# Exchange of 32 x 32 squares in whole 3 KB runs, with two buffers and a new order on three engines

### What is the reference?

```python
h = jnp.maximum(_layernorm(x, axis=-1), 0.0)                    # x: 6144 x 128
anchor_adj = jnp.einsum('md,de,ne->mn', h, weight, input)       # 6144 x 6144
scores = jnp.where(adj > 0, anchor_adj, NEG_PAD)
atten = jax.nn.softmax(scores / TEMPERATURE, axis=1)
return x + atten @ input
```

### What does the change do?

Before, an exchange DMA wrote three runs of 1 KB for each of its 32 partitions; now it writes one run of 3 KB, and the readers `hi_e` and `lo_e` pick their columns with another stride, so each part of them needs columns of all four quads. `squares` has a second buffer, in the space of the raw nodes, so a tile's squares wait for the exchange of two tiles before. `exp_e(t+1, 0)` goes ahead of `hi_p(t, 2)` and `hi_e(t, 0)` on ScalarE, and `exp_e(t+1, 1)` ahead of `hi_e(t, 1)`. On VectorE the first squares stand ahead of `mask(t+2, 2)`, the second ones ahead of `mask(t+2, 3)`, and a mask from chunk 3 on waits for all six `lo_e` of two tiles before. GpSimd converts the second third of the adjacency one step earlier and does no conversion between its `lo_e`. Three of the four quads of the exchange are issued ahead of `turn_d(t+1, 1)`, before it was two.

```diff
...
     H_TENSOR = 3
-    V_LOW = 2
     HEAD = 3
     TAIL = 5
...
         pT_lo = sb("pT_lo", [P, BANKS, TURN], fp16)
         split = sb("split", [P, D_TURNS, 2, TURN], fp16)
         pT_dma = sb("pT_dma", [P, D_TURNS, 2 * PER_TURN, P], fp16)
-        squares = sb("squares", [P, QUADS, E_TURNS * PER_TURN, QUAD], fp32)
+        squares_own = sb("squares_own", [P, QUADS, E_TURNS * PER_TURN, QUAD], fp32)
         hT = sb("hT", [P, 2, 2, P], fp16)
         h_centred = sb("h_centred", [P, 2, D], fp32)
         h = sb("h", [P, 2, D], fp32)
...
                                          for i in range(4)]
-        pT_e = [nodes_raw[:, i * PART:(i + 1) * PART, :].rearrange("q b d -> q (b d)").bitcast(fp16) for i in (0, V_LOW)]
+        freed = nodes_raw[:, 0:2 * PART, :].rearrange("q b d -> q (b d)")
+        squares = [squares_own, freed.rearrange("q (b k i) -> q b k i", b=QUADS, i=QUAD)]
+        pT_e = [nodes_raw[:, i * PART:(i + 1) * PART, :].rearrange("q b d -> q (b d)").bitcast(fp16) for i in range(2, PARTS)]
         ps_s = [pb(f"ps_s{i}", [P, SCORE], fp32) for i in range(2)]
         ps_t = [pb(f"ps_t{i}", [P, TURN], fp32) for i in range(BANKS)]
...
             return slice(turn * TURN, (turn + turns) * TURN)
-        def e_region(s, c):
-            return probs[:, s, columns(E_FIRST + E_PART * c, E_PART)].rearrange("q (a k i) -> q a k i", a=QUADS, i=QUAD)
+        def exchanged_part(s, first, turns):
+            part = probs[:, s, columns(E_FIRST, E_TURNS)].rearrange("q (a k i) -> q a k i", a=QUADS, i=QUAD)
+            return part[:, :, first * PER_TURN:(first + turns) * PER_TURN, :]
+        def e_halves(half, first, turns):
+            return half[:, first * TURN:(first + turns) * TURN].rearrange("q (k a i) -> q a k i", a=QUADS, i=QUAD)
         def exchanges(u, s):
...
                 for a in quads:
                     for b in range(QUADS):
-                        to = probs[b * QUAD:(b + 1) * QUAD, s, columns(E_FIRST, E_TURNS)]
-                        sp.dma_start(to.rearrange("j (c a x) -> j c a x", a=QUADS, c=E_PARTS)[:, :, a, :],
-                                     squares[a * QUAD:(a + 1) * QUAD, b, :, :].rearrange("j (c k) i -> j c (k i)", c=E_PARTS))\
+                        first = E_FIRST * TURN + a * (E_COLS // QUADS)
+                        sp.dma_start(probs[b * QUAD:(b + 1) * QUAD, s, first:first + E_COLS // QUADS],
+                                     squares[s][a * QUAD:(a + 1) * QUAD, b, :, :].rearrange("j k i -> j (k i)"))\
                             .then_inc(exchanged[s], 16)
             def exchange_ready(u):
...
                         .then_inc(hT_in[nxt], 16)
                 if has(at, 1):
                     exchange_ready(t + 1)
-                    exchange(nxt, range(0, 2))
+                    exchange(nxt, range(0, 3))
                     turn_d(t + 1, 1)
-                    exchange(nxt, range(2, QUADS))
+                    exchange(nxt, range(3, QUADS))
                     if at != 0:
                         sp.wait_ge(fin_done, t)
                     sp.dma_start(x_res[:, nxt, :], x_v[t + 1]).then_inc(x_res_in[nxt], 16)
...
                     .then_inc(v_lo_pool_done, 1)
             def lo_e(u, s, m):
-                c, g = m // E_PART, m % E_PART
-                pool.wait_ge(hi_e_done, u * E_PARTS + (c + 1))
+                pool.wait_ge(hi_e_done, u * E_PARTS + (m // E_PART + 1))
                 pool.sem_inc(pool_waited, 1)
-                hi, lo = [half[:, m * TURN:(m + 1) * TURN].rearrange("q (k a i) -> q a k i", a=QUADS, i=QUAD)
-                          for half in pT_e]
-                nc.gpsimd.tensor_tensor(lo, e_region(s, c)[:, :, g * PER_TURN:(g + 1) * PER_TURN, :], hi, ALU.subtract)\
-                    .then_inc(lo_e_done, 1)
+                hi, lo = [e_halves(half, m, 1) for half in pT_e]
+                nc.gpsimd.tensor_tensor(lo, exchanged_part(s, m, 1), hi, ALU.subtract).then_inc(lo_e_done, 1)
             make_h(0, 0)
             make_h(1, 1)
...
             convert(2, 0, 0)
             v_lo_pool(2)
             v_lo_pool(3)
+            convert(2, 0, 1)
             pool.wait_ge(v_lo_pool_done, PARTS)
             def step(t, par, at):
                 nxt = 1 - par
                 if has(at, 2):
-                    convert(t + 2, par, 1)
+                    convert(t + 2, par, 2)
                 if has(at, 3):
                     make_h(t + 3, nxt)
                     split_h(t + 3, nxt)
-                for m in range(4):
-                    lo_e(t, par, m)
-                if has(at, 2):
-                    convert(t + 2, par, 2)
-                for m in range(4, E_TURNS):
+                for m in range(E_TURNS):
                     lo_e(t, par, m)
                 if has(at, 3):
                     convert(t + 3, nxt, 0)
+                    convert(t + 3, nxt, 1)
             steps(pool, step)
...
             def hi_e(u, s, c, at):
                 act.wait_ge(exchanged[s], exchanges(u, s))
                 if at == 0:
-                    act.wait_ge(v_lo_pool_done, 1)
+                    act.wait_ge(v_lo_pool_done, PARTS - 1)
                 else:
                     act.wait_ge(pv_done, u * TURNS + (E_FIRST + E_PART * (c + 1) - TURNS))
-                part = pT_e[0][:, E_PART * c * TURN:E_PART * (c + 1) * TURN]
-                nc.scalar.activation(part.rearrange("q (k a i) -> q a k i", a=QUADS, i=QUAD), e_region(s, c), ACT.Copy)\
+                nc.scalar.activation(e_halves(pT_e[0], E_PART * c, E_PART), exchanged_part(s, E_PART * c, E_PART), ACT.Copy)\
                     .then_inc(hi_e_done, 1)
             def v_hi(i):
...
                 if has(at, 1):
                     exp_d(t + 1, nxt, 0)
                     hi_d(t + 1, 0)
+                    exp_e(t + 1, nxt, 0)
                 hi_p(t, 2, at)
                 hi_e(t, par, 0, at)
                 if has(at, 1):
-                    exp_e(t + 1, nxt, 0)
+                    exp_e(t + 1, nxt, 1)
                 hi_e(t, par, 1, at)
-                if has(at, 1):
-                    exp_e(t + 1, nxt, 1)
                 hi_e(t, par, 2, at)
                 if has(at, 1):
                     exp_d(t + 1, nxt, 1)
...
                 dve.wait_ge(coded, u * CONVS + (c + 1))
                 if j >= 3 and not (isinstance(u, int) and u < 2):
-                    dve.wait_ge(lo_e_done, (u - 2) * E_TURNS + E_PART * (j - 2))
+                    dve.wait_ge(lo_e_done, (u - 2) * E_TURNS + E_TURNS)
                 dve.wait_ge(scores_made, u * SCORES + (j + 1))
                 dve.sem_inc(dve_waited, 1)
                 c, part = j // PER_CONV, j % PER_CONV
...
             def turn_squares(u, s, i):
                 dve.wait_ge(exp_e_done, u * E_SUMS + (i + 1))
-                if not (isinstance(u, int) and u == 0):
-                    dve.wait_ge(exchanged[1 - s], exchanges(u - 1, 1 - s))
+                if isinstance(u, int) and u == 1:
+                    dve.wait_ge(v_lo_pool_done, 2)
+                elif not (isinstance(u, int) and u == 0):
+                    dve.wait_ge(exchanged[s], exchanges(u - 2, s))
                 turns = E_TURNS // E_SUMS
                 of = probs[:, s, columns(E_FIRST + i * turns, turns)].rearrange("q (k b j) -> q b k j", b=QUADS, j=QUAD)
-                nc.vector.transpose(squares[:, :, i * turns * PER_TURN:(i + 1) * turns * PER_TURN, :], of)\
+                nc.vector.transpose(squares[s][:, :, i * turns * PER_TURN:(i + 1) * turns * PER_TURN, :], of)\
                     .then_inc(squared, 1)
             def invert_sum(u, s):
...
                     lo_d(t + 1, 0)
                 if has(at, 2):
                     mask(t + 2, par, 1)
-                    mask(t + 2, par, 2)
                 if has(at, 1):
                     turn_squares(t + 1, nxt, 0)
                 if has(at, 2):
+                    mask(t + 2, par, 2)
+                if has(at, 1):
+                    turn_squares(t + 1, nxt, 1)
+                if has(at, 2):
                     mask(t + 2, par, 3)
                 if has(at, 1):
-                    turn_squares(t + 1, nxt, 1)
                     lo_d(t + 1, 1)
                 invert_sum(t, par)
                 if has(at, 2):
```

### What does the profiler show before the change?

One profiled execution on the slowest core, in us unless ns is written; L12 is line 12 of the kernel. 1 busy time (PEld: TensorE's weight loads), 2 busy tenths in 40 slices (PEclk: granted clock), 3 DMA queues, 4 the chain that ended last, 5 costly groups with the idle time before them and its releaser, 6 DMA issues.

```text
span 1355.8 us, 23907 instructions
## 1 busy us (share of the span) xinstructions
PE 975.5 (72%) x6990; PEld 634.2 (47%) x6990; DVE 793.8 (59%) x1430; ACT 687.8 (51%) x1040; POOL 736.6 (54%) x729
## 2 busy tenths in 40 slices
PE   7577667776777767776777677767776776677765
PEld 4245444544454445444544454445444554445444
DVE  6646654665466546655565556655665566546642
ACT  6545446444654455445544554455444644454444
POOL 5846546654665456545654565456554655466423
PEclk9889998888888888888888888888888888888877
DMA  8687878777877778677877777778777877788743
GB/s 299 181 237 217 198 200 236 216 202 196 227 226 195 202 220 234 192 201 212 240 192 203 207 230 207 202 198 239 207 203 200 233 212 202 198 235 214 172 98 85
DMA packets 298920, 280.23 MB, mean 207 GB/s; under 512 B 182032, under 2 KB 280464, under 8 KB 280464
## 3 DMA queue, kind: packets, MB, share of 16 engines
q1 hardware_dynamic: 291696, 276.65, 73.9%
q10 hardware_dynamic: 7200, 3.28, 0.9%
HBM read 160.50 MB, written 3.15 MB: 121 GB/s over the span
## 4 chain that ended last, share of the span: by engine, by line
SPq 38%; issue 19%; DVE 12%; PE 10%; DMA 9%; ACT 4%; POOL 3%; DVEq 1%; POOLq 0%; ACTq 0%
SPq L344 32%; DVE squares L685 10%; DMA pT_dma<-split 6%; SPq L359 4%; PE ps_s L853 4%; PE ps_o L883 4%; POOL nodes_raw L466 3%; DMA probs<-squares 3%; ACT probs L518 2%; PE ps_o L886 2%; ACT nodes_raw L551 1%; SPq L398 1%; DVE probs L655 1%; DVE chunk_max L655 1%; POOL adj_i L446 0%
## 5 line engine op out<-in xcount | busy, mean ns | idle before, releaser
L655 DVE CUSTOM_DVE_ANT_0 probs<-ps_s,adj_i 128x1024 f32<-128x1024 f32 x288 | 349.8, 1215 | 371.5 <-PE ps_s L853 308.5
L466 POOL TENSOR_TENSOR nodes_raw<-probs,nodes_raw 128x512 f16<-128x512 f32 x288 | 327.6, 1159 | 431.5 <-ACT nodes_raw L551 431.5
L853 PE MATMUL ps_s<-yT_hi,hT 128*128 128x512 f16 x1152 | 418.4, 404 | 7.0 <-DVE chunk_max L655 7.0
L883 PE MATMUL ps_o<-v,pT_dma 128*128 128x256 f16 x576 | 139.2, 320 | 350.0 <-DMA pT_dma<-split 264.9
L565 ACT ACTIVATE pT_hi<-ps_t 128x512 f16<-128x512 f32 x144 | 86.0, 597 | 516.7 <-PE ps_t L874 516.7
L446 POOL TENSOR_SCALAR adj_i<-adj_i 128x2048 uint32<-128x2048 int32 x144 | 272.6, 1906 | 11.1 <-DMA adj_i<-in_adj_dram 10.9
L883 PEld LDWEIGHTS ps_o<-v,pT_dma 128*128 128x128 f16 x576 | 63.7, 111 | 431.1 <-DMA pT_dma<-split 310.9
L853 PE MATMUL ps_s<-yT_lo,hT 128*128 128x512 f16 x576 | 240.0, 417 | 0.0
L551 ACT ACTIVATE nodes_raw<-probs 128x1024 f16<-128x1024 f32 x144 | 150.4, 1046 | 114.4 <-DMA probs<-squares 114.4
L883 PE MATMUL ps_o<-v,nodes_raw 128*128 128x256 f16 x1152 | 206.2, 273 | 0.0
L886 PE MATMUL ps_o<-v,nodes_raw 128*128 128x128 f16 x1152 | 198.3, 219 | 0.0
(11 more groups left out here) (77 smaller groups left out, 971.8 us busy)
## 6 DMA issues: line engine op xcount, KB each, us to landing
adj_i<-in_adj_dram SPq DMA_DIRECT2D x144, 1024.0 KB, 7.3
probs<-squares SPq DMA_DIRECT2D x768, 96.0 KB, 2.2
nodes_raw<-in_L_gnn_input_dram SPq DMA_DIRECT2D x6, 512.0 KB, 6.9
x_res<-in_x_dram SPq DMA_DIRECT2D x48, 64.0 KB, 1.8
out_dram<-fin ACTq DMA_DIRECT2D x48, 64.0 KB, 2.0
x_ln<-in_x_dram SPq DMA_DIRECT2D x46, 64.0 KB, 4.9
pT_dma<-split SPq DMA_TRANSPOSE x144, 3.1
hT<-h_split SPq DMA_TRANSPOSE x45, 7.1
```

What stands on the lines that cost most here:

```text
L466: nc.gpsimd.tensor_tensor(lo, e_region(s, c)[:, :, g * PER_TURN:(g + 1) * PER_TURN, :], hi, ALU.subtract)\
L655: nc.vector.tensor_tensor_reduce(out=probs[:, s, j * SCORE:(j + 1) * SCORE], in0=ps_s[j % 2][:, :], in1=codes(s, c)[:, part * SCORE:(part ...
L853: made = nc.tensor.matmul(ps_s[j % 2][:, q * 512:(q + 1) * 512], hT[:, s, part, :], y[:, cols], start=(part == 0 and y is yT_hi), stop=(pa ...
L883: nc.tensor.matmul(ps_o[:, 0:2 * D], hi[b], v[:, blk, :, :].rearrange("p s d -> p (s d)"), start=(order == 0 and b == 0), stop=(order == T ...
```

### How long did it take before?

| what | value |
|---|---|
| time, median of 3 | 1359.63 us (1358.95 to 1360.13) |
| time of the profiled execution | 1357.88 us |
| its span | 1355.8 us |
| PE busy | 975.5 us, 72% |
| DVE busy | 793.8 us, 59% |
| POOL busy | 736.6 us, 54% |
| ACT busy | 687.8 us, 51% |
| 16 DMA engines, main queue | 73.9% of the span, 276.65 MB |
| chain that ended last: SPq L344 (issue of the exchange) | 32% of the span |
| chain: DVE squares L685 | 10% |
| chain: SPq L359 (issue of transposing DMAs) | 4% |
| exchange DMAs | 768 of 96 KB, 2.2 us to landing |
| adjacency loads | 144 of 1024 KB, 7.3 us to landing |

### Did it help?

New time over old: 0.8322, so faster.

The changed kernel takes 1131.75 us (median of 4, 1126.94 to 1134.02) against 1359.29 us for the kernel before, measured in the same runs: a ratio of 0.8322 with a 95% interval of 0.8293 to 0.835, so it is faster by 227.5 us. The profiled execution has a span of 1124.8 us.

A forecast was written before the change was run, and what follows sets the result against it. No engine is full; a loop of 27.4 us sets the step. Less 2.8 and 3.4 us it is 21.2 us, with losses 22.3 us; 5.1 us saved on some 46 steps is 235 us: 1125 us, likely 1065 to 1205 us.

The forecast's parts named there:

- The loop: Five engines, from a tile's last transposing DMA through scores, VectorE and exchange back to it, set the step at 27.4 us.
- The first squares and one mask leave the loop: On VectorE, first squares no longer need the new scores and one mask moves behind the second squares: 2.8 us less.
- Cheaper issues: On SyncE's DMA queue, 16 exchange issues at no more than 0.43 us, not 0.65 us, give back 3.4 us or more.
- the prediction's slow case: Long exchange runs spread badly over DMA engines: 1.1 us an issue, step 31.8 us, time near 1560 us; slower: 0.04.
- the low clock behind the wait: On TensorE, part of its 20.3 us busy time a tile runs at a lower clock; no gain counted for it.
- The second buffer and the earlier exponentials only make this possible: In the changed kernel, these two enable the 6.2 us taken out of the loop and have no term of their own.
- The reserve of 1.1 us: Step expected at 22.3 us, not 21.2 us, for TensorE's wait on the last tile's finish, stretched DMA landings and later masks.

### Why the prediction came out as it did

The main cause of the gain is the order of the work in two places, on VectorE and on SyncE's DMA queue: it takes 2.8 us out of the loop that sets the step, and by way of TensorE's clock some 2 us more. With VectorE's new order alone the kernel before fell from 1359.7 to 1207.9 us; with three of the four quads of the exchange, not two, issued ahead of the second transposing DMA as well, it fell to 1149.9 us; the changed kernel has 1131.75 us. The prediction was 1125 us, between 1065 and 1205 us, and the measured time is close to it. That closeness is in part luck: a term of 3.4 us in its sum came to 0.3 us, and the 2.2 us of TensorE's clock, which the sum left out, and a reserve of 1.1 us that was not needed made up for it.

- The loop, right. It said that no engine bounds the kernel, but a loop of 27.4 us from the last transposing DMA of a tile through product, scores, mask, squares and exchange back to it. In the step shown the same loop is there with 22.0 us, where 22.3 us were forecast.
- The first squares and one mask leave the loop, 2.8 us, right. From the mask's start to the exchange it was 5.8 us and became 3.0 us. Putting VectorE's order back in the changed kernel took it to 1303.6 us, 3.7 us a tile more, and in the step read from its trace the mask's start and the exchange lie 6.0 us apart again; 32.6 us of the 172 us are waits of masks for low halves, which then stand in the loop.
- Cheaper issues, 3.4 us, wrong: this is the step that failed. It took the 0.65 us of an exchange DMA for a matter of its 96 runs and gave it at most the 0.43 us of a plain load once it had 32. The changed kernel issues such a DMA in 0.63 us; nor did it come to the 1.1 us of the prediction's slow case. The term is 0.3 us a tile, and with the runs of 1 KB put back alone the kernel took 1146.94 us, 15.2 us more.
- TensorE's clock, left out of the sum. The prediction named the low clock behind the wait and counted nothing for it. Before, the wait of 4.32 us was followed by a product at a granted clock of 0.50 (1.2 GHz) and scores at 0.62; now the longest wait of the step shown is 1.89 us and both run at 1.00 (2.4 GHz). From the product's start to the mask that is 5.2 us before and 3.0 us after, 2.2 us of the loop. Filling the wait in the kernel before with 28 matmuls more for each tile, with no other change, took it to 1270.2 us with product and scores at 1.00, so the clock alone is worth 89.5 us there. The Trainium skill, in "TensorE: Matmul & The Clock Gate", section "HAM oscillation — how this bites in real kernels", tells of waits for a DMA that let the clock fall, so that each following group of matmuls starts slow; this case's traces agree, with 0.50 behind 4.32 us of waiting.
- The small edit that it passed over. The third quad ahead of the second transposing DMA looks like nothing: the loop's queue issues the same DMAs in the same time. But TensorE now waits earlier, for that DMA, and less ahead of the last product. With two quads put back alone the changed kernel took 1201.26 us, 69.5 us more: its wait for the transposing DMAs is 4.04 us in one piece, with clocks of 0.58 and 0.62 behind it, where it is 1.19 and 1.89 us with three quads, with 1.00 behind it.
- "The second buffer and the earlier exponentials only make this possible", wrong. VectorE's order and the third quad reach 1149.9 us without either. With VectorE's order alone the first squares did wait 2.19 us for their late exponential, but the mask behind them waited another 2.75 us for scores, so this cost nothing.
- The reserve of 1.1 us, for the finish of the last tile, crowded DMA engines and later masks, was not needed. TensorE's waits for the finish fell from 85.0 us to 29.4 us in all. The main queue's share of the DMA engines rose from 73.9% to 88.3% and an exchange DMA landed after 3.4 us and not 2.2 us, but the transposing DMAs, which the loop waits for, still landed in 3.1 us. The masks that wait for all low halves stand behind the second squares, out of the loop; with VectorE's order put back one of them was in it, and such waits took 32.6 us.

Summed from the rows the loop lost 2.8 + 2.2 + 0.3 = 5.3 us, where 2.8 + 3.4 less 1.1 = 5.1 us had been forecast: the issues fell short by 3.1 us, and the clock with 2.2 us and the reserve with 1.1 us filled the gap. The whole gain of 227.5 us is 4.9 us on 46 steps, so the step shown lost a little more than the mean.

The largest piece of the loop that is left is the queue that issues. The 16 exchange DMAs keep it for 7.55 + 2.48 = 10.0 us of a step of 22.0 us and are 38% of the chain. The Trainium skill, in "DMA: Bandwidth & Descriptors", section "Issuing engines are not separate DMA queues", calls the time to start a DMA usually small relative to the DMA itself; here it is 0.63 us for a DMA that lands after 3.4 us, and sixteen stand in a row. That fewer or differently queued issues would help was not tried; the DMA engines, with a share of 0.93 to 0.95 from 300 to 900 us, may stand close behind.

### What carries over to other kernels?

In a kernel where no engine is full, write down the loop and ask of each instruction in it whether it needs what came just before; moving the first squares into an existing wait, and one mask behind the second squares, took 152 us off here. Count TensorE's work behind a long wait at the clock that the trace grants there, and look for an order that cuts the wait into pieces: here two waits of 2.38 and 1.79 us in place of one of 4.12 us came with 58 us less. Such an order does not help in every step, so look at the granted clock and not at the waits alone. Take the price of issuing a DMA from a DMA of the same kind, not from another that happens to have more runs.

### What did the runs show of the hardware that was not expected?

- An SBUF-to-SBUF DMA of 96 KB took 0.63 us to issue with 32 runs of 3 KB and 0.65 us with 96 runs of 1 KB, while the load of 128 runs of 512 B for the residual took 0.40 to 0.43 us and a 1 MB load of the adjacency, where it wasn't held up, 0.33 to 0.35 us. The number of runs does not order these prices; what does stays open.
- More matmuls made a kernel faster: 8334 in place of 6990, and 1270.2 us in place of 1359.7 us.
- In one step, behind a wait of 4.04 us, the clock fell not in the wait but shortly behind it: the first product matmul took 0.28 us, as at the full clock, and from 716.05 on they took 0.42 us. In the kernel before, the first one behind 4.32 us took 0.39 us already. So the first matmul alone does not tell the clock of a product. (TensorE's timeline of the changed kernel with two quads:)

```profile
715.85 0.30 PE L886 MATMUL ps_o<-v,pT_dma 128*128 128x256 f16 x1
715.96 0.29 PE L889 MATMUL ps_o<-v,pT_dma 128*128 128x128 f16 x1
716.05 0.42 PE L886 MATMUL ps_o<-v,pT_dma 128*128 128x256 f16 x1
```
